# Ternary stage: unused rows of the attention stacks cleared by DMA from a blank tile, values' stacks filled by VectorE, in place of GpSimd's fills of whole stacks

## The chip, the cores and the metric

The kernel runs on one core of a Trainium2 chip. The metric is the device time of one execution in microseconds (us), the median over the runs. An execution uses five engines with queues of their own: TensorE (PE in the profile, its weight loads PEld), VectorE (DVE), ScalarE (ACT), GpSimd (POOL) and SyncE (SP), which issues the DMAs.

## The reference

The reference is a chain of four transformer-like layers on x of shape (2, 512, 128), each with an attention or recurrent part and a feed-forward part. The change lies in the feed-forward part of the third layer, which has ternary weights:

```python
def _bitlinear(x, w_latent):
    scale = jax.lax.stop_gradient(jnp.clip(jnp.mean(jnp.abs(w_latent), axis=1, keepdims=True), 1e-05, None))
    tern = jnp.clip(jnp.round(w_latent / scale), -1.0, 1.0)
    w = w_latent + jax.lax.stop_gradient(tern - w_latent)
    return x @ (w * scale).T
```

x goes through a layer norm, the 512 hidden features get the ternary `w_fc` plus a gated low-rank path of rank 16 (`v`, `fast_b`, `u`), then a squared relu, then the ternary `w_proj`, and the result is added to x. The layer after it is a six-layer transformer with 16 heads of 8 features, with self and cross attention. Its masks and its normalization weights are prepared during the ternary stage.

## The kernel before, in words

`build` runs eight stages one after another. Between two stages `Core.release` puts a barrier over all engines, so a stage's work cannot start before the stage ahead has ended on every engine, SP's and POOL's queues included. `layer5_stage` is the ternary stage, and `layer3_stage` (the six-layer transformer) follows it.

All activations are stored with the 128 features on the partitions and 512 tokens of each of the B = 2 batch items along a row. Inside `ternary_stage` each engine has its own instruction list, written out in program order, and the lists meet in semaphores:

- PE does the layer norm's means (line 169) and variances (line 173), then 36 small products of the normalization weights `p6n` with the conditioning vector (line 1803, 128x2 each, called the gains below; two passes each in float32). After the 19th of them it waits for the first batch item's normalized x and does the low-rank product `v` (line 1809); after the last of them it does `v` of the second item. Then come the products with `fast_b` (line 1812), the transposes of the ternary weights (lines 1815 and 1818), eight pairs of products that make the hidden features (lines 1830 and 1831) and the down projection (line 1837).
- DVE subtracts the mean (line 1747), turns the sums of absolute weights into scales (lines 1749 to 1755), makes the ternary weights group by group (lines 1734 to 1742) and normalizes x (line 1761) between the second and the third group. Towards the end it makes the mask rows (line 1785), squares the hidden features (line 1789) and adds to x (line 1792).
- ACT sums the absolute weights (line 1720) and does the squares, logarithms and exponentials of the layer norm.
- POOL prepares storage for the stage that follows. The class `Stacks` holds `qst` and `kst` (128 x 16384 bfloat16 each), `kxt` (128 x 2464 bfloat16), and `va` and `vx` (128 x 4096 and 128 x 1024 float32). In the transformer, three parts of every query and key are stacked in nine blocks of 8 rows, so rows 0 to 71 are written there for each layer; row 72 (`MASK_ROW`) holds the mask, rows 96 and up (`SHIFT_ROW`) hold shifts, and the rest of rows 72 to 127 must be zero. POOL fills all five tiles with zeros over all 128 partitions (lines 1700 to 1704), then writes ones into a few columns of `va` and `vx` (line 1709).
- SP loads the masks and `p6n` (lines 1682 and 1683), waits until the mask rows are made and the first four fills are done, and then issues 14 DMAs of one row each into the stacks (lines 1687 to 1692). It waits for all of them at the end of the stage.

Of the kernel before, what the change touches and what calls it, by code (L numbers as in the profile page):

```python
# [7 lines left out]
BF16 = mybir.dt.bfloat16  # L8
# [7 lines left out]
B, T, D, S = 2, 512, 128, 77  # L16
NT = B * T
P = 128
# [8 lines left out]
NL3, H3, DH3, DFF3 = 6, 16, 8, 512  # L27
# [1601 lines left out]
MASK_ROW = DH3 * len(PAIRS)  # L1629
# [19 lines left out]
def ternary_stage(k, w, stacks):  # L1649
# [7 lines left out]
    with ExitStack() as ctx:  # L1657
        def sb(name, shape, dt=F32):
            return ctx.enter_context(nc.sbuf_tensor("t5_" + name, shape, dt))
# [5 lines left out]
        h = sb("h", [P, B, NB, T])  # L1665
        whole, norms = k.weights(ctx, "p6n")
        one16, mraw = sb("one16", [H3, T], BF16), sb("mraw", [H3, B, T + S], U8)
        mx = sb("mx", [H3, B, T + S], BF16)
        names = " ".join
        prep = Steps(k, "t5p", 1, pe="gains fcT projT", act=names(f"abs{g}" for g in range(G)),  # L1670
# [3 lines left out]
                   dve="vs bs sq0 sq1 sq2 sq3 res")  # L1674
        norms_in, masks_in, masks_made, rows_in = (k.semaphore("t6_" + n) for n in ("norms_in", "masks_in", "masks_made", "rows_in"))
        zeroed, consts = k.semaphore("t6_zeroed"), k.semaphore("t6_consts")
        block = ctx.enter_context(nc.Block())

        @block.sync
        def _(sp):  # L1680
            qst, kst, kxt = stacks.qst, stacks.kst, stacks.kxt
            sp.dma_start(mraw[:], k.dram["masks"]).then_inc(masks_in, 16)
            sp.dma_start(whole[:], k.dram["p6n"]).then_inc(norms_in, 16)
            sp.wait_ge(masks_made, 1)
            sp.wait_ge(zeroed, 4)
            for c in range(B):
                sp.dma_start(qst[MASK_ROW:MASK_ROW + 1, c], one16[:]).then_inc(rows_in, 16)
                sp.dma_start(kst[MASK_ROW:MASK_ROW + 1, c], mx[:, c, 0:T]).then_inc(rows_in, 16)
                sp.dma_start(kxt[MASK_ROW:MASK_ROW + 1, c], mx[:, c, T:T + S]).then_inc(rows_in, 16)
                for i in range(2):  # L1690
                    sp.dma_start(kst[SHIFT_ROW + i:SHIFT_ROW + i + 1, c], one16[:]).then_inc(rows_in, 16)
                    sp.dma_start(kxt[SHIFT_ROW + i:SHIFT_ROW + i + 1, c], one16[:, 0:S]).then_inc(rows_in, 16)
            sp.wait_ge(norms_in, 16)
            sp.wait_ge(rows_in, 16 * 14)

        @block.gpsimd
        def _(pool):
            F = nc.gpsimd.memset
            F(one16[:], 1.0).then_inc(zeroed, 1)
            F(stacks.qst[:], 0.0).then_inc(zeroed, 1)  # L1700
            F(stacks.kst[:], 0.0).then_inc(zeroed, 1)
            F(stacks.kxt[:], 0.0).then_inc(zeroed, 1)
            F(stacks.va[:], 0.0).then_inc(zeroed, 1)
            F(stacks.vx[:], 0.0).then_inc(zeroed, 1)
            pool.wait_ge(zeroed, 6)
            for b in range(2):
                for v in (stacks.va, stacks.vx):
                    for c in range(B):
                        F(v[:, c, :, b, :, 2 * DH3 + b:2 * DH3 + b + 1], 1.0).then_inc(zeroed, 1)
            nc.gpsimd.tensor_copy(stacks.identb[:], k.ident[:]).then_inc(consts, 1)  # L1710
            nc.gpsimd.tensor_tensor(stacks.center[:], k.ident[:], k.mean_w[:], ALU.subtract).then_inc(consts, 1)
            pool.wait_ge(zeroed, 14)
            pool.wait_ge(consts, 2)

        @block.scalar
# [11 lines left out]
        @block.vector  # L1727
        def _(dve):
            V = nc.vector

            def ternary(g):
                a, n = groups[g][2:]
                q = wq[:, g, 0:n]
                V.tensor_scalar(q, a, inv[:, g:g + 1], ROUND, ALU.mult, ALU.add).then_inc(*prep.sem(f"r{g}"))
                dve.wait_ge(*prep.at(f"r{g}"))
                V.tensor_scalar(q, q, -ROUND, None, ALU.add).then_inc(*prep.sem(f"d{g}"))
                dve.wait_ge(*prep.at(f"d{g}"))
                V.tensor_scalar(q, q, 1.0, -1.0, ALU.min, ALU.max).then_inc(*prep.sem(f"c{g}"))
                dve.wait_ge(*prep.at(f"c{g}"))
                V.tensor_tensor(q, q, a, ALU.subtract).then_inc(*prep.sem(f"q{g}"))  # L1740
                dve.wait_ge(*prep.at(f"q{g}"))
                V.tensor_tensor(q, q, a, ALU.add).then_inc(*prep.sem(f"s{g}"))
                dve.wait_ge(*prep.at(f"s{g}"))

            for c in range(B):
                dve.wait_ge(*ln.at("x.mean", c))
                V.tensor_tensor(k.cent[:, c], k.x[:, c], ps[:, 4 * c], ALU.subtract).then_inc(*ln.sem("x.cent", c))
            dve.wait_ge(*prep.at(f"abs{G - 1}"))
            V.tensor_scalar(scale[:, 0:NB], asum[:, 0:NB], 1.0 / D, None, ALU.mult).then_inc(*prep.sem("mean"))
            dve.wait_ge(*prep.at("mean"))  # L1750
            V.tensor_scalar(scale[:, NB:G], asum[:, NB:G], 1.0 / HID5, None, ALU.mult).then_inc(*prep.sem("mean2"))
            dve.wait_ge(*prep.at("mean2"))
            V.tensor_scalar(scale[:], scale[:], 1e-5, None, ALU.max).then_inc(*prep.sem("scale"))
            dve.wait_ge(*prep.at("scale"))
            V.reciprocal(inv[:], scale[:]).then_inc(*prep.sem("inv"))
            dve.wait_ge(*prep.at("inv"))
            for g in range(2):
                ternary(g)
            for c in range(B):
                dve.wait_ge(*ln.at("x.rstd", c))  # L1760
                V.tensor_tensor(k.xn[:, c], k.cent[:, c], k.rstd[:, c], ALU.mult).then_inc(*ln.sem("x.norm", c))
            ternary(2)
            for c in range(B):
                dve.wait_ge(*st.at("v", c))
                V.tensor_copy(low[:, c], ps[0:RANK5, 3 * c + 2]).then_inc(*st.sem("vs", c))
            ternary(3)
            for c in range(B):
                dve.wait_ge(*st.at("b", c))
                V.tensor_scalar(low[:, c], ps[0:RANK5, 3 * c + 2], w["gate"][0:RANK5], None, ALU.mult).then_inc(*st.sem("bs", c))
            ternary(4)  # L1770
            for g, (_, _, a, n) in enumerate(groups):
                ins = V.tensor_scalar(wq[:, g, 0:n], wq[:, g, 0:n], scale[:, g:g + 1], None, ALU.mult)
            ins.then_inc(*prep.sem("scaled"))
            dve.wait_ge(*prep.at("fcT"))
            V.tensor_copy(fcT[:].rearrange("p j n -> p (j n)"), ps[:, 6]).then_inc(*prep.sem("fcTs"))
            dve.wait_ge(*prep.at("projT"))
            V.tensor_copy(projT[:].rearrange("p j n -> p (j n)"), ps[:, 7]).then_inc(*prep.sem("projTs"))

            dve.wait_ge(*prep.at("gains"))
            V.tensor_tensor(stacks.gains[:], ps[:, 1, 0:NG * B].rearrange("p (j b) -> p j b", b=B),  # L1780
                            norms["norm_b"].unsqueeze(2).broadcast_to([P, NG, B]), ALU.add).then_inc(*prep.sem("bias"))
            dve.wait_ge(*prep.at("bias"))
            V.tensor_scalar(stacks.gains[:, 0:NG:2], stacks.gains[:, 0:NG:2], 1.0, None, ALU.add).then_inc(*prep.sem("one"))
            dve.wait_ge(masks_in, 16)
            V.tensor_scalar(mx[:], mraw[:], MASKED, None, ALU.mult).then_inc(masks_made, 1)
            for j in range(NB):
                for c in range(B):
                    dve.wait_ge(*st.at(f"relu{j}", c))
                    V.tensor_tensor(h[:, c, j], h[:, c, j], h[:, c, j], ALU.mult).then_inc(*st.sem(f"sq{j}", c))
            for c in range(B):  # L1790
                dve.wait_ge(*st.at("out", c))
                V.tensor_tensor(k.x[:, c], k.x[:, c], ps[:, 3 * c + 2], ALU.add).then_inc(*st.sem("res", c))
            dve.wait_ge(*prep.at("one"))
            for c in range(B):
                dve.wait_ge(*st.at("res", c))
# [762 lines left out]
def layer5_stage(k, w, stacks):  # L2558
    ternary_stage(k, w, stacks)
# [164 lines left out]
```

## Time and profile before

| what | value |
|---|---|
| median of 3 runs | 4336.03 us (4332.26 to 4339.48) |
| profiled execution, its time | 4336.59 us |
| profiled execution, its span | 4334.8 us |
| mean granted clock of TensorE | 0.96 of 2.4 GHz |
| ternary stage in the trace | about 2765 to 2867 us |

The profile is of one execution. Its times are measured from the start of its span, and the 1.8 us between span and time lie around it. A granted clock of 1.00 is 2.4 GHz, and 0.50 is 1.2 GHz.

### The profile page before, as it was taken

The numbers are of one execution on the slowest core, as the hardware profiler recorded it, in microseconds if no ns is written. First come the engines' busy times: TensorE is split into PE (matmuls) and PEld (weight loads), VectorE is DVE, ScalarE is ACT, GpSimd is POOL, SyncE is SP. The second block draws the span as 40 slices with busy tenths as digits, with TensorE's granted clock in tenths as the row PEclk, the third lists the DMA queues.
The fourth block names the chain that finished last, engine by engine and source line by source line (L and its number), as shares of the span: only waits on it lengthen the run. The fifth ranks groups of instructions, "written<-read, shape, count | busy, mean of one in ns | idle before, by whom it ended". The sixth has DMA issues, their size and how long they took to land. (4 is left out here: it accounts for less than half of the span.)

```text
span 4334.8 us, 67854 instructions
## 1 busy us (share of the span) xinstructions
PE 3659.7 (84%) x19196; PEld 2057.9 (47%) x19196; DVE 2698.2 (62%) x13488; ACT 2307.6 (53%) x6608; POOL 661.0 (15%) x2307
## 2 busy tenths in 40 slices
PE   7888888888888888888799999779898989898978
PEld 2356666666676666666533334322223232323222
DVE  3457777777777777777644454538575766666634
ACT  4456666666666666666543334216564646464633
POOL 0222222222222222222240000300001010101002
PEclk8999999999999999999999999759999999999979
DMA  0100000000000000000101000011111121212100
GB/s 10 59 1 1 1 1 2 2 1 2 2 1 1 2 1 2 2 1 2 37 1 39 1 1 1 23 60 47 61 47 60 47 67 40 80 32 73 30 20 5
DMA packets 48774, 93.57 MB, mean 22 GB/s; under 512 B 11296, under 2 KB 31792, under 8 KB 48144
## 3 DMA queue, kind: packets, MB, share of 16 engines
q1 hardware_dynamic: 48400, 89.22, 6.4%
q8 instruction: 156, 2.56, 0.3%
q14 instruction: 218, 1.79, 0.1%
HBM read 72.88 MB, written 15.39 MB: 20 GB/s over the span
## 5 line engine op out<-in xcount | busy, mean ns | idle before, releaser
L923 PE MATMUL ps<-g_dh,w_p 128*128 128x77 f32 x2032 | 453.0, 304 | 342.9 <-DVE g_dh L1014 342.9
L931 PE MATMUL ps<-g_dh,w_p 128*128 128x128 f32 x4064 | 662.6, 285 | 0.0
L2362 ACT ACTIVATE t_ex<-ps 128x1024 f32<-128x1024 f32 (+1 forms) x480 | 479.0, 1021 | 306.9 <-PE ps L2305 295.9
L2451 DVE TENSOR_REDUCE t_ncol<-ps 128x1 f32<-128x512 f32 x768 | 502.6, 684 | 115.4 <-PE ps L2279 110.4
L923 PEld LDWEIGHTS ps<-g_dh,w_p 128*128 128x128 f32 x2032 | 302.1, 188 | 537.4 <-DVE g_dh L1014 537.4
L988 DVE SCALAR_TENSOR_TENSOR g_used<-g_encg,g_e 128x77 f32<-128x77 f32 x3072 | 550.7, 229 | 0.0
L931 PEld LDWEIGHTS ps<-g_dh,w_p 128*128 128x128 f32 x4064 | 535.1, 191 | 0.0
L958 ACT ACTIVATE g_th<-ps 128x77 f32<-128x77 f32 x1024 | 242.4, 237 | 401.8 <-PE ps L923 401.8
L940 PE MATMUL ps<-g_th,g_vrep 128*128 128x77 f32 x2048 | 453.8, 303 | 0.0
L935 PE MATMUL ps<-g_dh,g_uhh 128*128 128x129 f32 x2032 | 437.0, 297 | 0.0
L997 DVE TENSOR_REDUCE g_ntop<-ps 128x1 f32<-128x77 f32 x1024 | 244.0, 238 | 259.0 <-PE ps L940 211.0
L970 ACT ACTIVATE g_hh<-ps,g_hin,g_tzr 128x1 f32<-128x1 f32 x1024 | 360.3, 352 | 34.5
L962 ACT ACTIVATE g_e<-ps,g_ntop 128x77 f32<-128x77 f32 x1024 | 333.1, 325 | 71.6 <-DVE g_ntop L997 11.1
L1037 POOL TENSOR_SCALAR g_omz<-g_tzr 128x1 f32<-128x1 f32 x1024 | 196.7, 192 | 1030.6 <-ACT g_tzr L967 1030.6
L967 ACT ACTIVATE g_tzr<-g_zr 128x2 f32<-128x2 f32 x1024 | 208.0, 203 | 208.2 <-DVE g_zr L992 159.1
L940 PEld LDWEIGHTS ps<-g_th,g_vrep 128*128 128x128 f32 x2048 | 304.6, 188 | 27.7
L935 PEld LDWEIGHTS ps<-g_dh,g_uhh 128*128 128x128 f32 x2032 | 308.5, 192 | 0.0
L2279 PE MATMUL ps<-t_kst,t_qst 96*128 96x512 bf16 x768 | 280.5, 392 | 30.4 <-DMA t_qst<-t_turn_q 15.2
L1001 DVE RECIPROCAL g_sinv<-ps 128x1 f32<-128x1 f32 x1024 | 172.6, 169 | 188.4 <-ACT g_e L962 149.7
L1014 DVE SCALAR_TENSOR_TENSOR g_dh<-g_hh,g_hist,g_omz 128x1 f32<-128x1 f32 x1024 | 224.7, 219 | 83.6 <-ACT g_hh L970 64.0
L2305 PE MATMUL ps<-t_qst,t_kst 128*128 128x512 bf16 x768 | 228.9, 380 | 49.5 <-ACT t_ex L2362 39.2
L1041 POOL TENSOR_TENSOR g_hist<-g_hist,g_dh 128x1 f32<-128x1 f32 x1024 | 196.4, 192 | 464.0 <-DVE g_dh L1014 464.0
(481 smaller groups left out, 5423.3 us busy)
## 6 DMA issues: line engine op xcount, KB each, us to landing
t_qst<-t_turn_q SPq DMA_DIRECT2D x288, 96.0 KB
t_kst<-t_turn_k SPq DMA_DIRECT2D x144, 96.0 KB
t_turn_q<-t_part SPq DMA_DIRECT2D x24, 384.0 KB, 2.9
t_turn_k<-t_part SPq DMA_DIRECT2D x12, 384.0 KB, 2.6
t_wf<-in_t_wf SPq DMA_DIRECT2D x6, 514.5 KB, 5.4
m_experts<-in_experts SPq DMA_DIRECT2D x1, 3072.0 KB, 12.2
t_wa<-in_t_wa SPq DMA_DIRECT2D x6, 448.0 KB, 3.4
t_wx<-in_t_wx SPq DMA_DIRECT2D x6, 448.0 KB, 4.1
```

Source lines behind the costliest of these rows:

```text
L923: M(att[c], w["att_h"], moved(c, t, S), start=False, stop=True, skip_group_check=True).then_inc(*st.sem("att", c))
L931: return M(gates[c][:, g], w["uh"][:, g * D:(g + 1) * D], moved(c, t, SPAN), start=False, stop=False, skip_group_check=True)
L935: M(ps[:, 4 * c + 2, 2 * SPAN:3 * SPAN + 1], uhh[:], moved(c, t, SPAN + 1), start=False, stop=True, skip_group_check=True).then_inc(*st.se ...
L940: M(score[c], vrep[:], th[:, c], start=True, stop=True, skip_group_check=True).then_inc(*st.sem("score", c))
L958: A(th[:, c], att[c], ACT.Tanh).then_inc(*st.sem("tanh", c))
L962: A(e[:, c], score[c], ACT.Exp, bias=ntop[:, c:c + 1], accum_out=esum[c])\
L970: A(hh[:, c:c + 1], plain[c], ACT.Tanh, bias=hin[:, c:c + 1], scale=tzr[:, c, 1:2])\
L988: V.scalar_tensor_tensor(out=used[:, c, g], in0=encg[:, g, c], scalar=1.0, in1=e[:, c], op0=ALU.mult, op1=ALU.mult, accum_out=mac[:, c, g: ...
L997: V.tensor_reduce(ntop[:, c:c + 1], score[c], AX, ALU.max, negate=True).then_inc(*st.sem("top", c))
L2279: M(ps[:, at], qst[0:SHIFT_ROW, c, h, t * P:(t + 1) * P], kst[0:SHIFT_ROW, c, h], start=True, stop=True)\
L2362: A(ex[0:kw, slot[pf, c, l, n]], ps[0:kw, at:at + 2], ACT.Exp, scale=SCALE).then_inc(*st[c].sem(f"{pf}e{n}"))
L2451: V.tensor_reduce(ncol[:, c, n % TT, n // TT:n // TT + 1], ps[:, at], AX, ALU.max, negate=True)\
```

## The change

The three large fills of `qst`, `kst` and `kxt` on POOL are removed. POOL fills a new small tile `blank` (128 x 2048 bfloat16) with zeros instead, and SP issues six DMAs that copy from it into rows 72 to 127 of the three stacks, for both batch items; rows 0 to 71 are no longer cleared. For `qst` and `kst` the 4 KB row of `blank` is read four times to fill 16 KB. SP waits for the two POOL fills ahead of these DMAs, and for the DMAs ahead of the 14 row DMAs. The fills of `va` and `vx` move to DVE, as its first two instructions of the stage; POOL waits for them before it writes the ones.

```diff
+        blank = sb("blank", [P, 4 * T], BF16)
...
+        filled, cleared = k.semaphore("t6_filled"), k.semaphore("t6_cleared")
...
             sp.dma_start(whole[:], k.dram["p6n"]).then_inc(norms_in, 16)
+            sp.wait_ge(filled, 2)
+            rest = slice(MASK_ROW, P)
+            for c in range(B):
+                for dst in (qst, kst):
+                    sp.dma_start(dst[rest, c].rearrange("p h n -> p (h n)").rearrange("p (r n) -> p r n", n=4 * T),
+                                 blank[rest].unsqueeze(1).broadcast_to([P - MASK_ROW, H3 // 4, 4 * T])).then_inc(cleared, 16)
+                sp.dma_start(kxt[rest, c].rearrange("p h n -> p (h n)"), blank[rest, 0:H3 * S]).then_inc(cleared, 16)
+            sp.wait_ge(cleared, 16 * 6)
             sp.wait_ge(masks_made, 1)
-            sp.wait_ge(zeroed, 4)
...
-            F(one16[:], 1.0).then_inc(zeroed, 1)
-            F(stacks.qst[:], 0.0).then_inc(zeroed, 1)
-            F(stacks.kst[:], 0.0).then_inc(zeroed, 1)
-            F(stacks.kxt[:], 0.0).then_inc(zeroed, 1)
-            F(stacks.va[:], 0.0).then_inc(zeroed, 1)
-            F(stacks.vx[:], 0.0).then_inc(zeroed, 1)
-            pool.wait_ge(zeroed, 6)
+            F(blank[:], 0.0).then_inc(filled, 1)
+            F(one16[:], 1.0).then_inc(filled, 1)
+            pool.wait_ge(zeroed, 2)
...
-            pool.wait_ge(zeroed, 14)
+            pool.wait_ge(zeroed, 10)
...
+            V.memset(stacks.va[:], 0.0).then_inc(zeroed, 1)
+            V.memset(stacks.vx[:], 0.0).then_inc(zeroed, 1)
             for c in range(B):
                 dve.wait_ge(*ln.at("x.mean", c))
```

On DVE, at the start of the ternary stage, the order before is this (`cent` is x less its mean, `t_scale` and `t_inv` are the ternary scales and their inverses):

```order
L1747 TENSOR_TENSOR cent<-x_res,ps 128x512 x2
L1749 TENSOR_SCALAR t_scale<-t_asum 128x4
L1751 TENSOR_SCALAR t_scale<-t_asum 128x1
L1753 TENSOR_SCALAR t_scale<-t_scale 128x5
L1755 RECIPROCAL t_inv<-t_scale 128x5
```

Of the change, at the same place:

```order
L1750 MEMSET t_va 128x4096
L1751 MEMSET t_vx 128x1024
L1754 TENSOR_TENSOR cent<-x_res,ps 128x512 x2
L1756 TENSOR_SCALAR t_scale<-t_asum 128x4
L1758 TENSOR_SCALAR t_scale<-t_asum 128x1
L1760 TENSOR_SCALAR t_scale<-t_scale 128x5
L1762 RECIPROCAL t_inv<-t_scale 128x5
```

Two fills stand ahead of the mean's subtraction, and nothing else moved on DVE; all its later lines have numbers higher by 7.

On POOL, the stage's start before (`t_one` is the row of ones):

```order
L1699 MEMSET t_one 16x512
L1700 MEMSET t_qst 128x16384
L1701 MEMSET t_kst 128x16384
L1702 MEMSET t_kxt 128x2464
L1703 MEMSET t_va 128x4096
L1704 MEMSET t_vx 128x1024
L1709 MEMSET t_va 128x8x4 x2
```

Of the change:

```order
L1708 MEMSET t_blank 128x2048
L1709 MEMSET t_one 16x512
L1714 MEMSET t_va 128x8x4 x2
L1714 MEMSET t_vx 128x2x4 x2
L1714 MEMSET t_va 128x8x4 x2
```

Five large fills went, and one of 2048 elements came.

On SP, from the stage's first DMA on, before:

```order
L1682 DMA t_mraw<-in_masks 16x1178
L1683 DMA w_p6n<-in_p6n 128x4644
L1687 DMA t_qst<-t_one 1x16x512
L1688 DMA t_kst<-t_mx 1x16x512
L1689 DMA t_kxt<-t_mx 1x16x77
```

Of the change:

```order
L1684 DMA t_mraw<-in_masks 16x1178
L1685 DMA w_p6n<-in_p6n 128x4644
L1690 DMA t_qst<-t_blank 56x4x2048
L1690 DMA t_kst<-t_blank 56x4x2048
L1692 DMA t_kxt<-t_blank 56x1232
L1690 DMA t_qst<-t_blank 56x4x2048
L1690 DMA t_kst<-t_blank 56x4x2048
L1692 DMA t_kxt<-t_blank 56x1232
L1696 DMA t_qst<-t_one 1x16x512
L1697 DMA t_kst<-t_mx 1x16x512
```

The six clearing copies stand on the queue directly behind the load of `p6n` and ahead of the 14 row DMAs.

## Rows read from the trace of the kernel before

**Rows 1.** The page's first line.

```profile
span 4334.8 us, 67854 instructions
```

**Rows 2.** Waits, 2750 to 2860 us: who for whom, us in total, times, longest.

```profile
PE ps L1809 <- DVE x_norm L1761: 22.5, 1, 22.5
```

**Rows 3.** Timeline, start of the ternary stage, POOL and DVE: start us, us, instruction.

```profile
2765.21 0.52 POOL L1699 MEMSET t_one<- 16x512 bf16 x1 [484.86 <-POOLq L98]
2765.68 13.74 POOL L1700 MEMSET t_qst<- 128x16384 bf16 x1
...
2768.94 0.69 DVE L1747 TENSOR_TENSOR cent<-x_res,ps 128x512 f32<-128x512 f32 x1 [0.92 <-PE ps L169]
2769.54 30.04 DVE L1749 TENSOR_SCALAR t_scale<-t_asum 128x4 f32<-128x4 f32 x1
...
2779.37 13.74 POOL L1701 MEMSET t_kst<- 128x16384 bf16 x1
2793.06 2.14 POOL L1702 MEMSET t_kxt<- 128x2464 bf16 x1
2795.15 3.50 POOL L1703 MEMSET t_va<- 128x4096 f32 x1
2798.61 0.94 POOL L1704 MEMSET t_vx<- 128x1024 f32 x1
...
2803.49 1.29 DVE L1761 TENSOR_TENSOR x_norm<-cent,rstd 128x512 f32<-128x512 f32 x2
```

**Rows 4.** Timeline, a mixture stage at 2149 us, POOL and DVE.

```profile
2149.05 6.67 POOL L704 TENSOR_SCALAR m_take<-m_third 60x2560 bf16<-60x2560 f32 x1
...
2152.14 3.67 DVE L758 TENSOR_SCALAR m_logit<-m_logit 128x128 f32<-128x128 f32 x1 [4.51 <-ACT m_logit L672]
```

**Rows 5.** Timeline, the ternary stage: layer norm, gains, v, and last instruction.

```profile
2770.34 1.12 PE L173 MATMUL ps<-sq,mean_w 128*128 128x512 f32 x2 [0.47 <-ACT sq L180]
...
2773.56 0.63 ACT L188 ACTIVATE rstd<-rstd 128x512 f32<-128x512 f32 x1
...
2774.40 7.30 PE L1803 MATMUL ps<-condT,w_p6n 128*128 128x2 f32 x38 [2.93 <-DMA w_p6n<-in_p6n]
...
2804.23 1.89 PE L1809 MATMUL ps<-x_norm,w_p 128*16 128x512 f32 x2 [22.54 <-DVE x_norm L1761]
...
2806.05 7.41 PE L1803 MATMUL ps<-condT,w_p6n 128*128 128x2 f32 x34
...
2866.38 0.69 DVE L1792 TENSOR_TENSOR x_res<-x_res,ps 128x512 f32<-128x512 f32 x1 [2.75 <-PE ps L1837]
```

**Rows 6.** DMA issues of the whole span: KB each, median us to landing.

```profile
t_turn_q<-t_part SPq DMA_DIRECT2D x24, 384.0 KB, 2.9
...
w_p6n<-in_p6n SPq DMA_DIRECT2D x1, 2322.0 KB, 8.7
...
t_kst<-t_one SPq DMA_DIRECT2D x4, 16.0 KB, 2.2
```

**Rows 7.** Stretches: us, busy PE, PEld, DVE, ACT, POOL, granted clock, DMA share, GB/s.

```profile
2774.00:2782.00 8.00, 7.30 (x38) 7.22 (x38) 8.00 (x1) 0.19 (x1) 8.00 (x2) 0.59 0.00 0
2826.00:2857.00 31.00, 31.00 (x32) 7.60 (x31) 6.25 (x11) 4.18 (x7) 0.00 (x0) 0.50 0.02 5
2860.00:2870.00 10.00, 8.11 (x18) 3.11 (x16) 1.37 (x2) 1.79 (x2) 0.00 (x0) 0.96 0.00 0
```

**Rows 8.** DVE's only two fills: ns min/median/max, first and last start, shapes.

```profile
L793 DVE MEMSET m_gate<- x2: 65/75/85, 2164.2 to 4283.9; 128x32 f32 x1, 128x8 f32 x1
```

**Rows 9.** Timeline of SP: the first and last of the 14 row DMAs.

```profile
2827.46 0.59 SPq L1687 DMA_DIRECT2D t_qst<-t_one  x1
...
2835.99 0.59 SPq L1692 DMA_DIRECT2D t_kxt<-t_one  x1
```

**Rows 10.** Groups of TensorE by form: busy us, mean ns, idle before.

```profile
L524 PE MATMUL ps<-condT,w_p 128*128 128x2 f32 x12 | 1.4, 244 | 0.0
```

**Rows 11.** DMA issues, 2875.1 to 2875.5 us: the first of six loads in a row.

```profile
t_wa<-in_t_wa SPq DMA_DIRECT2D x1, 448.0 KB, 3.2
```

## The prediction

> **What bounds the kernel now.** The kernel is a row of stages with a barrier between them, so a change in one stage is worth what it moves that stage's end, and I read only that stage. The span is 4334.8 us [rows 1]; the profiled execution took 4336.59 us, 0.56 above the median of 4336.03, so a saving read in the trace is taken off the median as it stands.
>
> The first view is the list of waits around the stage. Its largest wait of an engine in the middle of work is PE's: 22.5 us before the product `v` (L1809), for the normalized x that DVE makes in L1761 [rows 2]. The second view is the timeline of DVE and POOL, to see why x is late. A DVE instruction over 4 columns, L1749, takes 30.04 us: from 2769.54 to 2799.58. POOL fills five tiles without a gap from 2765.68 to 2799.55, and L1749 ends 0.03 us after the last fill [rows 3]. The same happens in another stage: L758, a DVE tensor_scalar over 128 columns, takes 3.67 us and ends at 2155.81, 0.09 after POOL's L704 ends at 2155.72 [rows 4]. Yet the subtraction L1747, whose second input is in PSUM, ran in 0.69 us in the middle of a fill [rows 3]. So I read L1749 as held by POOL's fills for some 30 us, until POOL pauses. PE had finished its first 38 gain passes at 2781.70 and then stood until 2804.23 [rows 5].
>
> **The change, part by part.**
>
> *POOL.* The five fills (13.74 + 13.74 + 2.14 + 3.50 + 0.94 us, [rows 3]) go. What comes is one fill of 2048 bfloat16 elements: 13.74 × 2048/16384 = 1.72 us. With the ones' 0.52 us, POOL is done at about 2765.2 + 2.2 = 2767.4, before DVE gets to L1749. The small fills and two constants behind them wait for DVE and are wanted only in the next stage.
>
> *DVE's two fills.* They stand ahead of the mean's subtraction. The trace has two DVE fills, 65 ns for 8 columns and 85 ns for 32 [rows 8], so 20/24 = 0.83 ns a column and 58 ns fixed: 5120 × 0.83 + 0.12 = 4.4 us. That is also what POOL took for the same tiles, 3.50 + 0.94. The bounds are half of it, 2.2 us (two columns at a time), and the rate of L1747, 0.69 us for 512 columns, which makes 6.9 us. I take 4.4, as the fill rows are the same operation. The Trainium skill (VectorE: DVE Perf Modes, Zero memsets can be issued as uint32 and Specifications) gives a memset one cycle per element at 0.96 GHz; by that the estimate is 5.3 us, and the gain below would be about 0.5 us smaller if the clock is low at the variances.
>
> Could POOL's two fills hold DVE's? Nothing in the trace has a DVE fill beside a POOL fill. L1747 was not held, L1749 was; the bounds are 0 and the whole 2.2 us. I take 0, since a fill reads nothing and so is nearer to L1747, which has one input in SBUF. The Trainium skill (SBUF — State Buffer, Who interferes with whom) says that a DVE instruction with at most one SBUF input outside the two-port modes does not contend with GpSimd, and lists no fill among those that do on this chip; by it the value is 0, and no run here shows it yet.
>
> So DVE's fills end at 2765.2 + 4.4 = 2769.6 (2767.4 to 2774.3 with all bounds), the two subtractions at 2771.0 (2775.7 at worst) instead of 2769.63. Before, the variances ended 1.83 us after that (2770.34 + 1.12 = 2771.46) and the last exponential 4.56 us after it (2774.19) [rows 3, 5]. Now they end at 2772.8 and 2775.6. At half clock the two variance products may take 1.1 us more, 2773.9. At worst they end at 2777.5 without, or 2778.6 with that.
>
> *What is late next.* PE does its gains after the variances and after `p6n` has landed; that was 2774.40 [rows 5], and it is still the later of the two, by 0.5 us or more. DVE's fills are hidden behind this load; without it they would cost about 1.4 us on the path. L1749 now runs at once, at about 2771.0; from its old end to L1761 it was 2803.49 − 2799.58 = 3.9 us, so DVE is ready to normalize x at 2775.1 and the exponentials let it finish by 2777. PE's first 38 gain passes end later than that. So the first `v` starts when the gains end: they, and no longer DVE, set the pace.
>
> *The gains.* They took 7.30 us at a mean granted clock of 0.59 [rows 5, 7]. The 34 passes at 1.2 GHz took 7.41 us, 0.218 each, so 38 would take 8.3 us; at 2.4 GHz L524's passes of the same shape took 1.4/12 = 0.117 us [rows 10], so 4.4 us. Which clock is granted at 2774 is open, as PE now idles longer ahead of the variances (it waits for DVE's fills) and shorter after them. I take 7.8 us, between the row and half clock. The first `v` starts at 2774.4 + 7.8 = 2782.2, at best 2778.8 and at worst 2778.6 + 8.3 = 2786.9, where it was 2804.23: 22.0 us earlier (17.3 to 25.4).
>
> *Behind it.* PE's and DVE's lists from the first `v` to the last addition are unchanged and wait only for each other, so they move as one piece, and the stage ends at 2867.07 − 22.0 = 2845.1 [rows 5]. The clock stays a cost there: 0.50 through the hidden products (2826 to 2857), and it rises only in the down projection [rows 7]. That rise may come a little earlier or later; I allow 2 us either way.
>
> *SP and the clears.* Six copies write 56 rows: 4 × 56 × 16384 bytes + 2 × 56 × 2464 = 3.95 MB. They are issued from 2767.4 on, at 0.59 us each [rows 9] on a queue that was idle, and follow `p6n` on it. Rates from rows: 384 KB within the chip in 2.9 us is 136 GB/s with its latency, `p6n` 2322 KB in 8.7 us is 273 GB/s [rows 6]. So 14 to 29 us after 2774, landing at 2789 to 2803. The row DMAs wait for the mask row anyway, which DVE now makes by 2827.46 − 22.0 = 2805.5. The 14 of them take 2835.99 + 0.59 − 2827.46 = 9.1 us to issue and 2.2 to land [rows 6, 9], so the clears have until 2845.1 − 11.3 = 2833.8. Cost 0; without this cover it would be up to 29 us.
>
> **Sum.** 4336.0 − 22.0 = 4314.0 us. The bounds 17.3 and 25.4 with 2 us for the clock give 4308.6 to 4320.7; three runs of before spread over 7 us, which is inside that.
>
> **Rivals.**
>
> *The clears slow the load of `p6n`.* They enter the same queue while some 7 us of it are left. If the two shared evenly, it would land up to 7 us later: 15 us saved, 4321. For it: gains start exactly with that landing. Against: in a train of six loads issued within 2.5 us, the first 448 KB landed in 3.2 us [rows 11], so a load isn't slowed much by those behind it. Partial delays fall between.
>
> *The clock rises early.* If TensorE were granted 2.4 GHz from the hidden products on, the 31 us from 2826 to 2857 would halve, some 16 us more: 4298. Against: PE was busy for 31.00 of these 31.00 us and the clock stayed at 0.50 [rows 7], and nothing in that stretch or right ahead of it is changed.
>
> *The clears end the stage (the slower side).* If they are much slower than the rows, SP holds the barrier. It decides once they end after 2833.8; the time is worse than before after 2855.8, that is at under 3.95 MB/88 us = 45 GB/s. By `p6n`'s 273 GB/s over 16 engines, 17 each, that means fewer than three engines at work. On one engine they would take 232 us and the time would be about 4336 + 144 = 4480. For it: a 56-row destination is in no row of the trace. The Trainium skill (DMA: Bandwidth & Descriptors, Why a DMA increments its semaphore by 16 and not by 1) takes the largest count up to 16 that divides the outer dimensions, which is 14 engines for 56 rows; no run here shows it yet.
>
> *The fills weren't what held L1749.* Then DVE still stands for 30 us, and the time is within 5 us of 4336. Against it: two instances that end within 0.1 us of POOL's work [rows 3, 4].
>
> **How the numbers follow.** The forecast has 0.78, the slowed load 0.11, the early clock 0.05, the slow clears 0.03, and the last 0.03. The range reaches over the slowed load and a little below the bound: 4305 to 4323. A measurement can tell about 0.2% here, 8.7 us. The forecast, the load and the clock are all faster by more: 0.94. Slow clears are partly slower (0.03), and the rest is the same (0.03).
>
> **What would show it.** L1756 (the old L1749) under 0.5 us and starting near 2771; PE's wait for `x_norm` gone, and L1816 (`v`) following the gains without a gap near 2782; the gains still released by `p6n` near 2774.4; two DVE fills of about 3.5 and 0.9 us; the clears landed before SP's wait for the mask row ends. The prediction is wrong if `p6n` lands late, if DVE's fills take more than 7 us, or if the last wait of the stage is SP's.

## The result, and the profile after

The changed kernel took 4309.18 us, the median of 6 runs (4303.58 to 4318.72). The kernel before, run beside it, took 4331.48 us (6 runs, 4324.38 to 4339.48). The ratio is 0.9953, with a 95% interval of 0.994 to 0.9966: 22.3 us less, where 22.0 were forecast. The forecast time, 4314.0 us, was taken off a median of three runs of the kernel before (4336.03 us); six runs gave 4331.48. The profiled execution is the slowest of the six (4318.72 us), so its span shows less of the saving than the median does. The page's first line:

```profile
span 4316.9 us, 67858 instructions
```

The timeline of the ternary stage, all engines, cut to the lines that answer to those of before; numbers of lines are higher by 7, and the x2 of a product are its two passes:

```profile
2762.74 1.80 POOL L1708 MEMSET t_blank<- 128x2048 bf16 x1 [485.83 <-POOLq L98]
...
2763.66 3.47 DVE L1750 MEMSET t_va<- 128x4096 f32 x1 [2.06 <-PEq L98]
...
2767.30 0.91 DVE L1751 MEMSET t_vx<- 128x1024 f32 x1 [0.16 <-issue]
2768.13 1.22 DVE L1754 TENSOR_TENSOR cent<-x_res,ps 128x512 f32<-128x512 f32 x2
2769.26 0.16 DVE L1756 TENSOR_SCALAR t_scale<-t_asum 128x4 f32<-128x4 f32 x1
...
2769.47 3.78 PE L173 MATMUL ps<-sq,mean_w 128*128 128x512 f32 x4 [2.94 <-ACT sq L180]
2773.05 8.11 PE L1810 MATMUL ps<-condT,w_p6n 128*128 128x2 f32 x38
...
2774.67 0.69 DVE L1768 TENSOR_TENSOR x_norm<-cent,rstd 128x512 f32<-128x512 f32 x1 [0.91 <-ACT rstd L188]
...
2781.08 1.89 PE L1816 MATMUL ps<-x_norm,w_p 128*16 128x512 f32 x2
...
2802.46 2.08 PE L1837 MATMUL ps<-x_norm,t_fcT 128*128 128x512 f32 x2
2804.47 2.07 PE L1838 MATMUL ps<-t_low,w_p 16*128 16x512 f32 x2
...
2834.51 9.65 PE L1844 MATMUL ps<-t_h,t_projT 128*128 128x512 f32 x16
...
2844.20 0.69 DVE L1799 TENSOR_TENSOR x_res<-x_res,ps 128x512 f32<-128x512 f32 x1 [2.75 <-PE ps L1844]
```

L1756, the old L1749, takes 0.16 us instead of 30.04 [rows 3]. PE's wait of 22.5 us for `x_norm` [rows 2] is gone; `v` (L1816) follows the gains without a gap. From POOL's first instruction to the end of the last addition, which I call the stage below, it is 2844.89 − 2762.74 = 82.15 us; before it was 2867.07 − 2765.21 = 101.86 [rows 3, 5]. The stage gives 19.7 us. The spans differ by 17.9: the stage began 2.5 us earlier, and 4.3 us were lost behind it, in stages that the change doesn't touch. I did not trace these to a place. In fills_late and clears_after_load (below), where what follows the stage is unchanged too, it took 1465.5 and 1475.8 us, and 1467.7 before; so 4.3 us lie within what single executions differ by there.

The load of `p6n` among SP's issues (start, us) and among the DMA issues of the stage (us to landing), and SP's waits (for whom, total, times, longest):

```profile
2763.14 0.49 SPq L1685 DMA_DIRECT2D w_p6n<-in_p6n  x1
...
w_p6n<-in_p6n SPq DMA_DIRECT2D x1, 2322.0 KB, 9.6
```

```profile
SPq L1694 <- DVE t_mx L1792: 32.4, 1, 32.4
...
SPq L1690 <- POOL t_one L1709: 1.4, 1, 1.4
```

The load of `p6n` took 9.6 us instead of 8.7 [rows 6], so it landed at 2772.7. SP's wait of 32.4 us ends with the mask row. It covers the clears too, but they had landed some 10 us earlier: at 2794 the DMA share is down to 0.02. The stretches (columns as in [rows 7]), the first while the load ran, the second while only the clears ran, the third behind them, the fourth with the hidden products, the fifth with the down projection:

```profile
2763.60:2772.70 9.10, 6.16 (x8) 1.85 (x6) 8.46 (x17) 5.12 (x11) 2.49 (x12) 0.50 0.91 301
2776.00:2790.00 14.00, 14.00 (x61) 12.30 (x60) 1.35 (x4) 0.00 (x0) 0.00 (x0) 0.50 0.92 183
2794.00:2795.00 1.00, 1.00 (x2) 0.00 (x0) 0.95 (x2) 0.00 (x0) 0.00 (x0) 0.50 0.02 2
2803.00:2835.00 32.00, 32.00 (x33) 7.98 (x32) 6.09 (x11) 4.56 (x8) 0.00 (x0) 0.50 0.02 5
2839.00:2844.00 5.00, 5.00 (x12) 1.99 (x10) 0.69 (x1) 0.00 (x0) 0.00 (x0) 0.94 0.00 0
```

The clears moved 183 GB/s, inside the forecast's 136 to 273. The hidden products ran at 0.50, that is 1.2 GHz, as before.

### The profile page after: what moved, and what is told of

It reads as the page before. It is cut to its first block and busy times, and to the rows that moved or that the text cites. A ratio compares the mean times of both kernels' runs of the same rounds, so it can differ in the third digit from the quotient of the medians.

```text
span 4316.9 us, 67858 instructions
## 1 busy us (share of the span) xinstructions
PE 3661.9 (85%) x19196; PEld 2059.9 (48%) x19196; DVE 2689.8 (62%) x13490; ACT 2334.1 (54%) x6608; POOL 628.0 (15%) x2303
## 5 line engine op out<-in xcount | busy, mean ns | idle before, releaser
L1014 DVE SCALAR_TENSOR_TENSOR g_dh<-g_hh,g_hist,g_omz 128x1 f32<-128x1 f32 x1024 | 224.5, 219 | 64.0 <-ACT g_hh L970 16.4
```

## The experiments

The theory is the prediction's: POOL's fills hold DVE's L1749 (a tensor_scalar), and through it `x_norm`, `v` and the whole chain behind. The rivals were that the gain comes from something else in the change, that POOL also holds other DVE work, and, on the sizes, that the clears' traffic or DVE's fills cost something. A second question came up on the way: what the 32 us of hidden products at half clock are. All numbers of a stage are from one profiled execution; the time of before and a time with a ratio are medians of several runs, another is one run. A ratio is to runs of the kernel before beside it, whose median lay between 4325.75 and 4331.48 us, so times of different rows compare less well than ratios.

| kernel | `v` after start, us | `p6n`, us | hidden products, us | stage, us | time, us |
|---|---|---|---|---|---|
| before | 39.0 | 8.7 | 32.05 | 101.86 | 4331.48 |
| the change | 18.3 | 9.6 | 32.05 | 82.15 | 4309.18, ratio 0.9953 |
| fills_late | 16.4 | 8.8 | 32.06 | 80.34 | 4307.55, ratio 0.9957 |
| values_on_dve | 34.7 | 8.5 | 28.95 | 94.82 | 4324.26 |
| pauses | 37.9 | 8.8 | 17.49 | 84.67 | 4304.79, then 4323.26, ratio 0.999 |
| one_fill_back | 20.5 | 8.4 | 32.04 | 84.1 | 4310.41 |
| clears_after_load | 15.2 | 8.7 | 32.06 | 79.37 | 4315.87 |
| fills_behind | 18.9 | 10.2 | 32.04 | 82.81 | 4321.32 |
| padded_u | 15.9 | 9.8 | 15.33 | 60.35 | 4289.52, ratio 0.9908 |
| padded_wait | 15.2 | 8.5 | 15.83 | 60.18 | 4283.74, ratio 0.9907 |
| padded_wait_v | 11.1 | 9.0 | 15.56 | 54.13 | 4281.56, ratio 0.9902 |
| before_padded | 39.9 | 8.7 | 15.16 | 84.20 | 4310.44, ratio 0.9968 |

Hidden products are counted from the start of the first to the start of the down projection.

**fills_late**: the kernel before, with all of POOL's large fills moved behind the mask row; no fill is taken away.

```diff
             F(one16[:], 1.0).then_inc(zeroed, 1)
+            pool.wait_ge(masks_made, 1)
             F(stacks.qst[:], 0.0).then_inc(zeroed, 1)
```

> The kernel before with POOL's five large fills whole and on POOL, but started only when DVE has made the mask row, its last tensor_scalar of the stage. Theory A (a fill on POOL holds DVE's tensor_scalar, and that is all that the change removed): L1749 under 0.5 us, first v about 16.5 to 18 us after the stage's start instead of 39.0, mask row at about 40 us; the fills then run from 40 to 74 us, the row DMAs from about 70 to 81.5 us, so the stage takes about 82 us instead of 101.9 and the kernel about 20 us less than before (ratio 0.9954), as with the change. Theory B (the time went with POOL's work itself): stage 102 us or longer, no gain. Theory C (a fill holds every DVE instruction that uses SBUF twice): the squares L1789 stretch to 13 us and the stage is over 100 us.

It took 4307.55 us (6 runs), ratio 0.9957 (0.9941 to 0.9974), the gain of the change within the interval. The timeline of POOL and DVE:

```profile
2760.42 0.16 DVE L1750 TENSOR_SCALAR t_scale<-t_asum 128x4 f32<-128x4 f32 x1
...
2795.72 13.76 POOL L1701 MEMSET t_qst<- 128x16384 bf16 x1 [39.12 <-DVE t_mx L1786]
...
2802.59 0.69 DVE L1790 TENSOR_TENSOR t_h<-t_h 128x512 f32<-128x512 f32 x1 [3.32 <-ACT t_h L1726]
```

The same five fills on the same engine cost nothing once they stand beside other work: the gain is not in the copies, but in what the fills no longer hold. And the squares L1790, with both inputs in SBUF, take 0.69 us beside a fill as without one, so not every DVE instruction is held.

**values_on_dve**: the kernel before, with only the fills of `va` and `vx` on DVE.

```diff
-            F(stacks.va[:], 0.0).then_inc(zeroed, 1)
-            F(stacks.vx[:], 0.0).then_inc(zeroed, 1)
...
+            V.memset(stacks.va[:], 0.0).then_inc(filled, 1)
+            V.memset(stacks.vx[:], 0.0).then_inc(filled, 1)
```

> The kernel before with only the fills of va and vx moved to DVE; POOL keeps the three stacks. Theory A: POOL ends its fills 4.4 us earlier, at 29.9 us after the stage's start; L1749 ends there instead of at 34.4, and the stage takes 97.4 us instead of 101.9. Rival (DVE's own fills cost what POOL's save, since DVE is the engine that is late): stage 102 us or more.

The timeline:

```profile
2756.65 13.74 POOL L1701 MEMSET t_qst<- 128x16384 bf16 x1
...
2757.11 3.47 DVE L1745 MEMSET t_va<- 128x4096 f32 x1 [2.06 <-PEq L98]
...
2762.71 23.49 DVE L1751 TENSOR_SCALAR t_scale<-t_asum 128x4 f32<-128x4 f32 x1
...
2784.03 2.14 POOL L1703 MEMSET t_kxt<- 128x2464 bf16 x1
...
2814.24 1.20 PE L1833 MATMUL ps<-t_low,w_p 16*128 16x512 f32 x2
```

The hold now ends at 2786.20, where POOL's last large fill ends (2786.17). DVE's fill of `va` lies wholly inside POOL's fill of `qst` and both take what they take elsewhere (3.47 us in fills_behind, where POOL stands still, and 13.74 before): the question that the trace of before left open, answered with 0. The stage was 2.6 us shorter than expected, for the second to the fourth of the sixteen hidden products ran at the higher clock (1.20 us and less, not 2.07).

**one_fill_back**: the change, with POOL's fill of `qst` put back behind its small ones; the clears wait for it.

```diff
-            sp.wait_ge(filled, 2)
+            sp.wait_ge(filled, 3)
...
             F(one16[:], 1.0).then_inc(filled, 1)
+            F(stacks.qst[:], 0.0).then_inc(filled, 1)
```

> The changed kernel with one large fill, of qst, back on POOL behind its two small ones; the clearing copies wait for it. Theory A: L1756 is held from about 6.6 to 16.1 us after the stage's start (9.5 us instead of 0.16); DVE has x normalized some 4.6 us later, at 20.7 instead of the 18.3 at which the gains let v start, so 11 of the 13.7 us are hidden behind the load and the gains, and the stage takes about 84.5 us instead of 82.2. Rival (one fill alone does not hold DVE, only a queue of them): L1756 0.2 us and stage 82 us.

```profile
2762.90 9.45 DVE L1757 TENSOR_SCALAR t_scale<-t_asum 128x4 f32<-128x4 f32 x1
...
2776.90 1.89 PE L1817 MATMUL ps<-x_norm,w_p 128*16 128x512 f32 x2 [5.38 <-DVE x_norm L1769]
```

In its timeline the hold is back, up to the end of that fill (2772.32), and PE waits for `x_norm` again, 5.38 us. `v` came 20.5 us after the start, as worked out (20.7).

**pauses**: the kernel before, with POOL waiting between its fills for the fill just done.

```diff
             F(stacks.qst[:], 0.0).then_inc(zeroed, 1)
+            pool.wait_ge(zeroed, 2)
             F(stacks.kst[:], 0.0).then_inc(zeroed, 1)
+            pool.wait_ge(zeroed, 3)
...
```

> The kernel before with a wait on POOL between the large fills, for the end of the one ahead. Theory A1 (DVE is let in whenever POOL pauses): L1749 ends after the first large fill, about 14.3 us after the stage's start, a later tensor_scalar is held by the second, about 13.7 us, and others by the third to fifth; x normalized at about 38 us as before, stage about 102 us. Theory A2 (DVE waits until POOL's whole list is through): one hold of 30 us on L1749 as before, stage about 102 us. With A1 the holds are in pieces, with A2 in one.

```profile
2762.53 9.80 DVE L1753 TENSOR_SCALAR t_scale<-t_asum 128x4 f32<-128x4 f32 x1
2772.36 0.15 DVE L1755 TENSOR_SCALAR t_scale<-t_asum 128x1 f32<-128x1 f32 x1
2772.54 13.58 DVE L1757 TENSOR_SCALAR t_scale<-t_scale 128x5 f32<-128x5 f32 x1
...
2819.10 1.12 PE L1835 MATMUL ps<-t_low,w_p 16*128 16x512 f32 x2
```

The one hold of 30 us falls into five, one to the end of each fill. Between two fills DVE gets in for one or two instructions. The sum stays, and `v` comes only 1 us earlier. Yet the stage was 84.67 us and the run 4304.79, against the theory: its hidden products took 1.12 us each, not 2.07. So it was run again with more runs:

> The kernel with pauses between POOL's fills, timed. Theory: its one fast time, 4304.8, came from the clock granted in the hidden products (1.00 there in that trace, 0.50 in that of before), not from the pauses, since DVE normalized x as late as before: median within 5 us of before's, ratio between 0.998 and 1.002, single runs spread over some 20 us. Rival (pauses are worth 25 us): median about 4305, ratio 0.994.

It took 4323.26 us (12 runs, 4309.71 to 4336.57), ratio 0.999 (0.9978 to 1.0002): the pauses show no gain in the median. Both profiled executions show the short hidden products (17.5 us), and they are the fastest runs of the two sets, 4304.79 and 4309.71 us; by their times most of the other runs didn't have them, which no trace shows. Why they came there is open.

**clears_after_load**: the change, with SP's wait for `p6n` moved ahead of the clears.

```diff
             sp.wait_ge(filled, 2)
+            sp.wait_ge(norms_in, 16)
             rest = slice(MASK_ROW, P)
...
-            sp.wait_ge(norms_in, 16)
             sp.wait_ge(rows_in, 16 * 14)
```

> The changed kernel with the clearing copies held back on SP until the load of p6n has landed. Theory: the copies behind the load slowed it from 8.7 to 9.6 us to landing, so it lands at 8.7 again and the gains start 0.9 us earlier, 9.2 us after the stage's start; the copies end about 33 us after the start, ahead of the mask row at 41. Stage about 81.3 us at the same clock. Rival (the later landing was chance): 9.6 or anything between, without relation to the copies.

**fills_behind**: the change, with DVE's two fills moved behind the third group of ternary weights.

```diff
-            V.memset(stacks.va[:], 0.0).then_inc(zeroed, 1)
-            V.memset(stacks.vx[:], 0.0).then_inc(zeroed, 1)
             for c in range(B):
...
             ternary(2)
+            V.memset(stacks.va[:], 0.0).then_inc(zeroed, 1)
+            V.memset(stacks.vx[:], 0.0).then_inc(zeroed, 1)
```

> The changed kernel with DVE's two fills behind the third group of ternary weights, where DVE waits for the first v anyway. Theory (the fills ahead of the mean's subtraction were hidden behind the load of p6n): the scales run about 4.5 us after the stage's start instead of 6.5, the variances end by 7 us, but the gains still start at about 10 us with the load; they take between 5 and 8.3 us with the clock, so the stage is 79.5 to 82.5 us. Rival (the fills were on the path): first v 4.4 us earlier, stage under 78 us.

PE's timeline in the run with the waiting clears:

```profile
2765.64 3.39 PE L173 MATMUL ps<-sq,mean_w 128*128 128x512 f32 x4 [2.94 <-ACT sq L180]
2768.87 5.32 PE L1810 MATMUL ps<-condT,w_p6n 128*128 128x2 f32 x38
```

And in the run with the fills behind:

```profile
2776.95 8.27 PE L1810 MATMUL ps<-condT,w_p6n 128*128 128x2 f32 x38 [3.94 <-DMA w_p6n<-in_p6n]
```

With nothing queued behind it the load landed after 8.7 us, yet the gains started only 0.35 us earlier after the stage's start than in the change (9.96 against 10.31 us): now the variances, which end at 2769.03, release them. That `v` came at 15.2, and the stage took 79.37 us and not the expected 81.3, is the clock in the gains, 5.32 us instead of 8.11. With the fills out of the way the variances are done 6.7 us after the start, but the gains wait 3.94 us more for the load and start at 10.66; the stage, 82.81 us, came out just above the expected 79.5 to 82.5. So the load, slowed by the clears, and the variances, behind DVE's fills, end together; taking away one of the two starts the gains 0.35 us earlier at most, and taking away both (fills_late) starts them at 9.2.

**padded_u**: the change, with the low-rank half of the hidden products over 128 rows instead of 16. `low` gets 128 partitions that POOL fills with zeros, so the added rows add nothing to the products; `uT all` is the same weights with all 128 rows of their tile, zeros too behind the 16. The edit, cut to its main lines:

```diff
...
-        low = sb("low", [RANK5, B, T])
+        low = sb("low", [P, B, T])
...
+            F(low[:], 0.0).then_inc(filled, 1)
...
-                    M(ps[:, 3 * c + j % 2], w["uT"][:, j * P:(j + 1) * P], low[:, c], start=False, stop=True)\
+                    M(ps[:, 3 * c + j % 2], w["uT all"][:, j * P:(j + 1) * P], low[:, c], start=False, stop=True)\
```

> The changed kernel with the low-rank half of the hidden products over 128 rows instead of 16: the rows of the moved tile are filled with zeros by POOL at the stage's start, those of the weights are zeros in memory. Same columns, same results. Theory D (the products over 16 rows are what keeps TensorE's clock at 1.2 GHz through the hidden products, and whether a run escapes this is chance): the clock rises within about 3 to 7 us of the hidden products' start, as in the down projection, the rest of them go at about 1 us each instead of 2, they take 19 to 21 us instead of 32, the stage about 70 us instead of 82, and the kernel is 8 to 14 us faster than the change in the median. Rival (rows in use do not matter to the clock): stage 82 us, no difference to the change.

The same padding alone on the kernel before is **before_padded**:

> The kernel before with only the padding of the low-rank products. Theory (the two savings are separate: the fills' hold delays the start of the chain, and the clock sets the length of the hidden products behind it): VectorE's hold of 30 us stays, its first value product stays 39 us after the stage's start, the hidden products take 15 to 18 us in place of 32 at a granted clock that rises to 1.00, and the kernel is 14 to 19 us faster than before (ratio 0.9955 to 0.997). Rival (the clock rises only because the work comes without a long pause before it, which the change brings): the hidden products stay at 0.50 and 32 us, and the time within 4 us of before.

The timeline of padded_u:

```profile
2803.18 2.08 PE L1840 MATMUL ps<-x_norm,t_fcT 128*128 128x512 f32 x2
2805.05 1.61 PE L1841 MATMUL ps<-t_low,w_p 128*128 128x512 f32 x2
2806.50 1.02 PE L1840 MATMUL ps<-x_norm,t_fcT 128*128 128x512 f32 x2
...
2818.51 7.03 PE L1847 MATMUL ps<-t_h,t_projT 128*128 128x512 f32 x16
```

One stretch of it (clock third from the end):

```profile
2806.00:2818.00 12.00, 12.00 (x29) 5.37 (x28) 4.53 (x7) 4.18 (x7) 0.00 (x0) 0.99 0.05 12
```

The timeline of before_padded:

```profile
2762.64 30.82 DVE L1752 TENSOR_SCALAR t_scale<-t_asum 128x4 f32<-128x4 f32 x1
...
2798.11 1.89 PE L1813 MATMUL ps<-x_norm,w_p 128*16 128x512 f32 x2 [22.69 <-DVE x_norm L1764]
...
2822.63 1.02 PE L1834 MATMUL ps<-x_norm,t_fcT 128*128 128x512 f32 x2
...
2834.64 7.03 PE L1841 MATMUL ps<-t_h,t_projT 128*128 128x512 f32 x16
```

Eight times as many rows in every second product, and half the time: from 2806 on, behind the first pair, the granted clock is 0.99 and no longer 0.50, and they take 15.33 us instead of 32.05, the down projection 7.03 instead of 9.65. On the kernel before the hold and PE's wait stay as they were and the hidden products take 15.16 us; it took 4310.44 us against 4325.75 (ratio 0.9968, 0.9955 to 0.9981). The two savings add, as far as the intervals tell: 22.3 us for the change and 15.3 for the padding make 37.6, and the kernel with both took 40.4 us less than before (4289.52 against 4329.91; ratio 0.9908, 0.9895 to 0.9921).

**padded_wait** and **padded_wait_v**: padded_u with the clears waiting for `p6n`, and that with both `v` ahead of the gains on PE and the products with `fast_b` inside them. Of the second edit only added lines are shown:

```diff
+            for c in range(B):
+                pe.wait_ge(*ln.at("x.norm", c))
+                M(ps[0:RANK5, 3 * c + 2], w["vT"], k.xn[:, c], start=True, stop=True).then_inc(*st.sem("v", c))
             pe.wait_ge(norms_in, 16)
...
+                if j == NG // 4:
+                    for c in range(B):
+                        pe.wait_ge(*st.at("vs", c))
+                        M(ps[0:RANK5, 3 * c + 2], w["fastT"], low[0:RANK5, c], start=True, stop=True).then_inc(*st.sem("b", c))
```

> The kernel with the low-rank products padded to 128 rows, and its clears issued only once the norm weights have landed. Theory (the clears behind the load slow it, and what the load gives back stays on the chain to the stage's end): the weights land 8.4 to 8.8 us after their issue in place of 9.8, the gains start about 1 us earlier or where the variances end, the stage from POOL's first fill to DVE's last product takes 57 to 60 us in place of 60.4, and the kernel is 1 to 3 us faster than the padded one (about 4287 us). Rival (the landing moves, but PE's order or the clears, which now end later, take it back): the stage stays at 60 us or longer and the time within 1 us of the padded kernel's 4289.5 us.

> The same, with the value products of both items ahead of the gains in PE's order. Theory (the first value product waits on PE's order behind half of the gains, and the stacks' chain hangs on it): the first value product comes 13 to 15 us after POOL's first fill, the masks 2 to 4 us earlier, and the stage takes 2 to 4 us less than in the run with the waiting clears. Rival (the gains, 13 us of PE at the low clock, have to be over before the scaling in any case and only move behind): the value products come earlier, but the stage's end moves by less than 1 us.

PE in the first:

```profile
2766.76 3.55 PE L174 MATMUL ps<-sq,mean_w 128*128 128x512 f32 x4 [3.22 <-ACT sq L181]
2770.15 5.17 PE L1813 MATMUL ps<-condT,w_p6n 128*128 128x2 f32 x38
...
2794.72 1.12 PE L1825 MATMUL ps<-ident,t_wq 128*128 128x128 f32 x4 [4.91 <-DVE t_wq L1782]
```

PE in the second:

```profile
2769.21 1.03 PE L1813 MATMUL ps<-x_norm,w_p 128*16 128x512 f32 x2 [0.79 <-DVE x_norm L1770]
...
2775.95 11.25 PE L1816 MATMUL ps<-condT,w_p6n 128*128 128x2 f32 x52
2787.06 1.09 PE L1824 MATMUL ps<-ident,t_wq 128*128 128x128 f32 x4
```

The waiting clears give nothing, the rival of the expectation: ratio 0.9907 (0.9892 to 0.9922) beside 0.9908, stage 60.18 beside 60.35 us. The load lands 1.3 us sooner, but the gains start 10.1 us after the stage's start, where the variances end, as in padded_u (10.2). The early `v` comes 4.1 us sooner, DVE's ternary work behind it is done while PE does the gains, and PE's wait of 4.91 us ahead of the transposes is gone. The stage is 6.05 us shorter, more than the 2 to 4 expected. The median is only 2.2 us lower (4281.56 against 4283.74, both against 4325.75), and the two intervals of the ratio overlap. So the order shortens the stage; what it is worth on the whole kernel these runs don't settle.

## Why the prediction was right

*L1749 is held by POOL's fills.* Shown, from three sides: later fills free it (0.16 us), fewer fills end the hold earlier (23.49 us), and one fill put back brings 9.45 us of it back. The Trainium skill (SBUF — State Buffer, Who interferes with whom) says that tensor_scalar may take the port pair that VectorE shares with GpSimd and is then blocked by an instruction of GpSimd that came first. These traces agree: 9.45 us of hold, to the end of the fill put back. It says "for the whole instruction"; here the hold went through five instructions that followed each other without a wait, and ended after each where POOL waited for a semaphore.

*POOL's new fill*: 1.80 us, forecast 1.72. *DVE's fills*: 3.47 + 0.91 = 4.38 us, forecast 4.4 from two rows of 8 and 32 columns [rows 8]. The Trainium skill's rate for a memset (VectorE: DVE Perf Modes, Zero memsets can be issued as uint32 and Specifications) gave 5.3; the measurement decides against it. *POOL's fills don't hold DVE's*: right, by values_on_dve. That the load hides them held only because the load was late too. It had landed at 2772.7; the gains began at 2773.05, straight behind the variances. With the load at its old speed (clears_after_load) they began at 9.96 us after the stage's start, where 9.2 is the load's own time, so the fills then cost 0.8 us.

*The gains start with `p6n` at 9.2 us after the stage's start.* It was 10.31, 1.1 later, and both the load and the variances were late. The load took 9.6 us: in the runs with the clears behind it, it took 9.6 to 10.2 us, in those without 8.4 to 9.0 (the table). That is the first rival in small. And DVE's first fill began 0.92 us after POOL's, which I had taken as the same moment, so the subtractions ended 6.6 us after the start, and not 5.8. The variances ended 3.9 us behind them, at 2773.25, where I had allowed 2.9 with the lower clock: before, the first of the two products began at 2768.74, ahead of the second subtraction, and now both followed it. That is 10.5 us after the start, and not 8.7. So one of the prediction's signs failed: the variances, and not `p6n`, were the last that the gains waited for.

*The gains*: 8.11 us, all at 0.50; I took 7.8. That is one execution's clock: in five other kernels with DVE's fills in the same place (values_on_dve, one_fill_back, clears_after_load, padded_u, padded_wait) they took 5.0 to 5.7 us. So `v` is 20.7 us earlier in the stage, not 22.0.

*Behind it the piece moves as one*, with 2 us for the clock. From `v` to the end it was 62.84 us before [rows 5] and is now 63.81. All of the 0.97 lies in the down projection, where the clock rose later: from its start to the end 10.38 us, 9.41 before. 22.0 − 1.1 − 0.3 − 1.0 gives the 19.7 of the stage within 0.1. That the median fell by 22.3, so near to 22.0, is in part luck: the profiles show 2.4 us less than forecast in the stage, and the interval of the ratio reaches from 14.7 to 26.0 us.

*The clears cost nothing behind the load*: right. They moved 183 GB/s and had landed by 2794, and SP's wait ended at 2804 with the mask row. The rule that I weighed for the slow side, 14 engines for 56 rows (the Trainium skill, DMA: Bandwidth & Descriptors, Why a DMA increments its semaphore by 16 and not by 1), would cap the mean share at 14/16 = 0.875 if it were the same 14 for all six copies; the trace of the change shows 0.92 with only the clears under way, that of clears_after_load 0.82. But the share doesn't count engines: it adds up the times of packets, and reads 1.08 for 1.2 us of the load before. The last two (columns as in [rows 7]):

```profile
2778.00:2788.00 10.00, 10.00 (x32) 5.79 (x31) 2.63 (x7) 0.00 (x0) 0.00 (x0) 0.50 0.82 168
...
2768.80:2770.00 1.20, 1.06 (x3) 0.23 (x2) 1.06 (x2) 0.34 (x1) 1.20 (x1) 1.00 1.08 464
```

How many engines one copy uses, no run shows.

*The early clock* was a rival at 4298, and its price was right: the 16 us are there (padded_u), but it takes other rows in the products. The argument against it, that nothing in that stretch is changed, held in the profile of the change. It didn't hold for the pauses, whose two profiles show the higher clock with the same products as before, nor for three products of values_on_dve.

## What to carry to other kernels

When a short instruction shows a duration a hundred times that of its size, look at what the other engines do at its end: here it ended with another engine's fills, and a duration was really a wait. Such fills needn't be made cheaper or given to another engine; one wait that puts them beside work that isn't held gave the same 0.4%. Where two arms end together, here a load and the work behind two fills, no trial that shortens one alone shows what they cost.

## What the runs showed of the hardware that was not expected

- TensorE was busy for all of 32 us in the hidden products and stayed at a granted clock of 0.50 (1.2 GHz) where every second product used 16 of the 128 rows. With zeros in the other 112 rows it rose to 0.99 (2.4 GHz) behind the first pair, and the stage lost 16.7 us of products for 0.94 us of one more fill on POOL. The rows aren't the whole condition: with the pauses, and 16 rows, the clock rose too.
- DVE's tensor_scalar stayed held across the boundaries of POOL's fills, and got in where POOL waited for its own last fill: 9.80 and 13.58 us instead of one hold of 30.04.
- A copy within SBUF that is queued behind a load from HBM slows it: 8.4 to 9.0 us became 9.6 to 10.2.
